# A graph network on one core: scatters written out, chunks counted by fours, 52 gathers in the front

## The chip, the core and the metric

The kernel runs on one core of a Trainium2 chip. The core has TensorE (matmuls; its weight loads are shown as PEld), VectorE (DVE in the profile), ScalarE (ACT), GpSimd (POOL) and SyncE (SP), which run side by side and meet at semaphores, and 16 DMA engines that serve the queues of SyncE, ScalarE and GpSimd. The metric is the device time of one execution, in microseconds; the median of several runs is compared.

## What is computed

N = 3125 nodes with D = 256 numbers each, E = 50000 edges sorted by `dst`. Two residual blocks follow each other: a graph attention network of two layers, and one step of a gated graph network.

```python
h = relu(layernorm(x))
z = einsum('ni,hoi->nho', h, W1)                  # 4 heads of 64
alpha = segment_softmax(leaky(es[src] + ed[dst]), dst)
m = segment_sum(alpha * z[src], dst)              # first aggregation
z2 = elu(m) @ W2.T
x = x + segment_sum(alpha2 * z2[src], dst)        # second aggregation
h = relu(layernorm(x)); h = batch_norm(h)         # mean and variance over the nodes
a_in  = segment_sum((h @ W_in + b_in)[src] * edge_weight, dst)       # third aggregation
a_out = segment_sum((h @ W_out + b_out)[dst] * edge_weight_n2, src)  # the edges backwards
x = x + gated step of (a_in, a_out, h)
```

`dst` is drawn as 3125 times the square of a uniform number, so low nodes have more edges than high ones.

## The kernel before, in words

**Chunks and items.** The edges lie in EC = 392 chunks of CH = 128, and the nodes in NT = 25 tiles of TN = 125. An item is a chunk together with one tile that it touches; where a chunk reaches over a tile boundary it gives two items. There are NI = 416 items (392 plus 24 boundaries). `find` works out on VectorE, for each item, its tile (`tcol`), its chunk (`jcol`) and the chunk's place in a ring of R = 52 (`slot`). `fetch` (GpSimd) loads the edge rows of the items, `split` takes their parts on VectorE, and `spread_rows` (GpSimd) writes small tables to DRAM and reads them back on one partition, from where the engines load them into registers, 13 items at a time (`numbers`, L915).

**Aggregation.** For each chunk GpSimd gathers the 128 rows `z[src]` of 1 KB by one indirect DMA into the ring (`gather`, L1699). For each item VectorE makes a 128 x 125 selection matrix, TensorE multiplies it with the gathered rows, and VectorE adds the product onto the tile in `acc` (`add_item`, L931). In the first aggregation (`aggregate_heads`) VectorE and ScalarE scale the rows for the heads before. `landed` (L925) makes an engine wait, at every fourth item n, for the gathers of chunks n to n + 3. `ring_turn` (L906) makes GpSimd wait, at every fourth chunk from the 52nd on, until the items that may use the old content of the place are done (item n + 3 - R + NT).

**The edges backwards.** `Matches` finds for each edge the weights of equal edges, and `back_at`, `back_w` say for each chunk to which cells of the dense table `back` its 128 weights go. SyncE first fills `back` with zeros (43 DMAs of 1 MB, `clear_back`). `send_back` (L1469) then writes the weights by one indirect DMA per chunk (a scatter). It goes in halves of 28: two copies bring the half into `stage_bp` and `stage_bw`, and a loop over registers runs the rounds of 56. There are three parts: 168 chunks in the front, 168 between the first and the second aggregation, and 56 behind the second.

**Order on GpSimd.** Sort keys and cells; `spread_rows` with 16 gathers after its first DMAs and 16 after its second (`ahead`, AHEAD = 32); `firsts_out`, which reads four small columns back and waits for them; the wait for the clearing (`s_zero`) and the cells; 168 scatters; the gathers of the first aggregation from the 33rd on; 168 scatters; all gathers of the second; 56 scatters; then the third aggregation. GpSimd takes no part in the fences that divide the stages of the other engines.

**Order on the others.** Front with the projection; `edge_softmax` of layer 1 (52 groups of 8 items, whose rows `row_local` and `row_other` SyncE loads four groups ahead); first aggregation, before which VectorE sets `acc` to zero; second projection and softmax; second aggregation; layer norm and batch norm, whose results go to `h_tab` in five parts, each in three pieces: rows 0 to 64 from SyncE, the other two from ScalarE (`store_part`). SyncE then waits for all scatters (`s_sent`) and loads the first two blocks of `back` (`block_load`, L1853) for the third aggregation.

## Time and profile before

| | |
|---|---|
| median of 3 runs | 2402.15 us (2401.11 to 2407.02) |
| the profiled execution | 2397.64 us, span 2395.9 us |
| TensorE, weight loads | 1646.1 us (69% of the span), 1182.8 us (49%) |
| VectorE | 1519.9 us (63%) |
| ScalarE | 412.6 us (17%) |
| GpSimd | 1658.3 us (69%) |
| granted TensorE clock | 0.788 of full speed on average, 0.99 from 1711 to 2300 us |
| DMA | 342.26 MB, 143 GB/s over the span |

The page shows the busy time of each engine, the span in 40 slices, the DMA queues and the costliest groups of instructions. The timeline shows the instructions of an engine in order, and behind each, in square brackets, how long the engine had been idle and what ended that (`<-`); "issue" stands for nothing that the profile shows. q0 is GpSimd's DMA queue, q1 SyncE's, q10 ScalarE's.

### The profile page before, as it was taken

The numbers are of one execution on the slowest core, as the hardware profiler recorded it, in microseconds if no ns is written. First come the engines' busy times: TensorE is split into PE (matmuls) and PEld (weight loads), VectorE is DVE, ScalarE is ACT, GpSimd is POOL, SyncE is SP. The second block draws the span as 40 slices with busy tenths as digits, with TensorE's granted clock in tenths as the row PEclk, the third lists the DMA queues.
The fourth block names the chain that finished last, engine by engine and source line by source line (L and its number), as shares of the span: only waits on it lengthen the run. The fifth ranks groups of instructions, "written<-read, shape, count | busy, mean of one in ns | idle before, by whom it ended". The sixth has DMA issues, their size and how long they took to land. (4 is left out here: it accounts for less than half of the span.)

```text
span 2395.9 us, 38839 instructions
## 1 busy us (share of the span) xinstructions
PE 1646.1 (69%) x8812; PEld 1182.8 (49%) x8813; DVE 1519.9 (63%) x4441; ACT 412.6 (17%) x1747; POOL 1658.3 (69%) x1732
## 2 busy tenths in 40 slices
PE   4547763666666756464655555564599999999985
PEld 3326661343333334353443333343477877877852
DVE  5749987666666666587655555557555555555556
ACT  4200003554444454100000000002100000000013
POOL 3747777777777777777777777777476666666632
PEclk9655555778877778655777777777799999999999
DMA  8997850333333321595333333321555655556523
GB/s 341 320 378 158 160 99 17 94 100 101 100 102 102 102 80 29 150 229 144 105 105 105 106 106 106 105 85 45 158 195 178 202 168 198 187 174 202 167 90 121
DMA packets 135810, 342.26 MB, mean 143 GB/s; under 512 B 39040, under 2 KB 53470, under 8 KB 126897
## 3 DMA queue, kind: packets, MB, share of 16 engines
q1 hardware_dynamic: 60944, 172.61, 23.7%
q0 software_dynamic: 71664, 159.88, 23.0%
q10 hardware_dynamic: 3088, 8.56, 1.2%
q8 instruction: 34, 0.56, 0.1%
q14 instruction: 80, 0.66, 0.1%
HBM read 275.69 MB, written 65.22 MB: 142 GB/s over the span
## 5 line engine op out<-in xcount | busy, mean ns | idle before, releaser
L1700 POOL DMA_INDIRECT ring<-z_tab,chunk_ix x784 | 763.1, 973 | 243.4 <-issue 224.2
L1116 POOL DMA_INDIRECT ag_rowb<-h_tab,ag_ixb x416 | 400.8, 963 | 184.2 <-issue 114.8
L1486 POOL DMA_INDIRECT back<-stage_bw,stage_bp x392 | 404.8, 1033 | 133.1 <-issue 122.3
L935 DVE TENSOR_TENSOR acc<-acc,bank 125x261 f32 (+1 forms) x832 | 351.3, 422 | 146.9 <-PE bank L1083 140.2
L1083 PE MATMUL bank<-ring,ag_selb 128*125 x832 | 296.1, 515 | 206.1 <-DMA ring<-z_tab,chunk_ix 130.0
L1020 PE MATMUL bank<-ag_scl,ag_selb 128*125 128x261 f32 x832 | 300.9, 497 | 181.7 <-DVE acc L935 155.7
L2123 PE MATMUL bank<-hb,block_in 125*125 125x257 f32 (+2 forms) x1400 | 363.0, 380 | 19.6 <-DMA block_in<-back 19.6
L1083 PEld LDWEIGHTS bank<-ring,ag_selb 128*125 128x125 f32 x832 | 199.3, 254 | 302.9 <-issue 265.2
L1178 DVE TENSOR_TENSOR acc<-acc,bank 125x256 f32 x416 | 175.3, 421 | 230.2 <-PE bank L1211 229.1
L1020 PEld LDWEIGHTS bank<-ag_scl,ag_selb 128*125 128x125 f32 x832 | 176.2, 236 | 276.3 <-DVE ag_selb L984 181.0
L2123 PEld LDWEIGHTS bank<-hb,block_in 125*125 125x125 f32 (+2 forms) x1400 | 262.2, 187 | 63.3 <-DMA block_in<-back 20.5
L796 PE MATMUL bank<-s_part,es_shared 125*128 125x100 bf16 (+1 forms) x2496 | 157.8, 234 | 136.7 <-DVE es_e L778 53.9
L1211 PE MATMUL bank<-ag_rowb,ag_selb 128*125 128x256 f32 x832 | 239.4, 380 | 7.6 <-DMA ag_rowb<-h_tab,ag_ixb 7.2
L965 ACT ACTIVATE ag_scl<-ring,w_all 128x64 f32 x832 | 238.6, 334 | 0.0
L984 DVE TENSOR_SCALAR ag_selb<-col,dst_local 128x125 f32<-128x125 f32 x416 | 119.9, 288 | 148.0 <-issue 137.2
L796 PEld LDWEIGHTS bank<-s_part,es_shared 125*128 125x128 bf16 x2496 | 140.4, 124 | 147.1 <-issue 84.6
L1058 DVE TENSOR_SCALAR ag_selb<-col,dst_local,w_all 128x125 f32<-128x125 f32 x416 | 159.6, 385 | 68.5 <-issue 39.2
L1211 PEld LDWEIGHTS bank<-ag_rowb,ag_selb 128*125 128x125 f32 x832 | 153.7, 187 | 75.2 <-issue 48.4
L1166 DVE TENSOR_SCALAR ag_selb<-col,dst_local,dst_weight 128x125 f32<-128x125 f32 x416 | 148.2, 357 | 33.5 <-PE bank L1211 33.0
L988 DVE TENSOR_TENSOR ag_scl<-ring,w_all 128x128 f32<-128x128 f32 x416 | 118.9, 286 | 18.7 <-DMA ring<-z_tab,chunk_ix 18.5
L963 ACT ACTIVATE ag_scl<-w_all 128x5 f32<-128x5 f32 x416 | 81.7, 196 | 254.2 <-DMA ring<-z_tab,chunk_ix 160.9
L1391 PE MATMUL bank<-key_part,ident_h 98*128 98x512 f16 x198 | 87.6, 549 | 16.1 <-SPq L181 9.9
(328 smaller groups left out, 1672.9 us busy)
## 6 DMA issues: line engine op xcount, KB each, us to landing
block_in<-back SPq DMA_DIRECT2D x25, 1750.0 KB, 9.6
back<-w_all SPq DMA_DIRECT2D x42, 1024.0 KB
es_shared<-row_local SPq DMA_DIRECT2D x104, 256.0 KB
es_shared<-row_other SPq DMA_DIRECT2D x104, 256.0 KB
ring<-z_tab,chunk_ix POOLq DMA_INDIRECT x784
ag_rowb<-h_tab,ag_ixb POOLq DMA_INDIRECT x416, 3.4
back<-stage_bw,stage_bp POOLq DMA_INDIRECT x392
gate_tab<-base_res SPq DMA_DIRECT2D x25, 250.0 KB
```

Of the source, the lines that this page charges most:

```text
L796: nc.tensor.matmul(o, sel_o[0:TN, b, k * CH:(k + 1) * CH], s_part[:, m, 0:H * NT], start=(m == 0), stop=(m == 2))
L935: nc.vector.tensor_tensor(o, o, bank[k % 4][0:TN, 0:W], ALU.add).then_inc(s_added, 1)
L965: last = nc.scalar.activation(scaled[:, k % SEL, h * HID:(h + 1) * HID], ring_flat[:, bass.ds(at + h * HID, HID)], ACT.Copy, scale=w_all[: ...
L1020: nc.tensor.matmul(bank[k % 4][0:TN, 0:WA], sel[:, k % SEL, :], scaled[:, k % SEL, :], start=True, stop=True).then_inc(s_product, 1)
L1058: nc.vector.tensor_scalar(sel[:, k % SEL, :], col[:, 0:TN], it_d["local"][:, bass.ds(n, 1)], w_all[:, bass.ds(n, 1)], ALU.is_equal, ALU.mu ...
L1083: nc.tensor.matmul(bank[k % 4][0:TN, 0:W], sel[:, k % SEL, :], ring_flat[:, bass.ds(at, W)], start=True, stop=True).then_inc(s_product, 1)
L1116: nc.gpsimd.indirect_dma_start(rows[:, k % RB, 0:D], None, table, bass.IndirectOffsetOnAxis(ap=ix[:, k:k + 1], axis=0)).then_inc(s_rows[k ...
L1178: nc.vector.tensor_tensor(o, o, bank[k % BANKS][0:TN, 0:W], ALU.add).then_inc(s_added, 1)
L1211: nc.tensor.matmul(bank[k % BANKS][0:TN, 0:W], sel[:, k % RING, :], rows[:, k, 0:W], start=True, stop=True).then_inc(s_product, 1)
L1486: nc.gpsimd.indirect_dma_start(back, bass.IndirectOffsetOnAxis(ap=stage_bp[:, h, k:k + 1], axis=0), stage_bw[:, h, k:k + 1], None).then_in ...
L1700: nc.gpsimd.indirect_dma_start(ring[:, n % R, 0:D], None, table, bass.IndirectOffsetOnAxis(ap=chunk_ix[:, n:n + 1], axis=0)).then_inc(s_ro ...
L2123: last = nc.tensor.matmul(bank[4][0:TN, 0:HW], block_in[0:high, b, t * TN:(t + 1) * TN], hb[0:high, t * HW:(t + 1) * HW], start=first, sto ...
```

## The change

- `send_back` is written out: one scatter per chunk, straight from columns of `back_at` and `back_w`; the staging tiles, their copies and waits are gone, and one wait for all 392 scatters stands before `s_sent`. The parts keep their sizes (168, 168, 56).
- `find` makes a further number for each item, the group of four chunks that its chunk belongs to, plus one; it goes through DRAM into `it_d["lands"]`. In `aggregate_one` (second aggregation) SyncE waits for the gathers by groups of four and counts the groups in `s_fours`; TensorE loads, at every fourth item n, the number of item n + 3 into a register and waits for that count.
- The rows of the first four groups of the first softmax are issued from ScalarE's queue instead of SyncE's.
- AHEAD is 52: 16 gathers after the first DMAs of `spread_rows`, 36 after the second, ahead of `firsts_out`. `acc` is set to zero by GpSimd there, not by VectorE before the first aggregation.
- All three pieces of the stores to `h_tab` are issued from ScalarE.
- Temporary tiles share memory with others.

```diff
--- before.py
+++ after.py
@@ -376,7 +374,7 @@
         firsts_i = sb("firsts_i", [BP, 4], I32, front)
-        AHEAD = 2 * TURN
+        AHEAD = R
         zero = w_all[:, 0:RUN]
...
@@ -445,6 +444,9 @@
                 c(v.tensor_copy(slot_i[:], slot[:]))
+                c(v.tensor_scalar(slot[:], jcol[:], 0.25, -0.45, ALU.mult, ALU.add))
+                c(v.tensor_scalar(slot[:], slot[:], ROUND, ROUND - 1.0, ALU.add, ALU.subtract))
+                c(v.tensor_copy(four_i[:], slot[:]))
                 dve.drain().then_inc(s_j, 1)
...
@@ -502,6 +504,7 @@
                 pool.dma_start(slot_tab.rearrange("(p q) -> p q", q=IQ), slot_i[:]).then_inc(s_t, 16)
+                pool.dma_start(land_tab.rearrange("(p q) -> p q", q=IQ), four_i[:]).then_inc(s_t, 16)
                 pool.wait_ge(s_rw, 1)
...
@@ -509,9 +512,10 @@
                 between(0)
-                pool.wait_ge(s_t, 32)
+                pool.wait_ge(s_t, 48)
                 pool.dma_start(it["tiles"][:], tile_tab.rearrange("(o n) -> o n", o=1)).then_inc(s_tl, 16)
                 pool.dma_start(it["slots"][:], slot_tab.rearrange("(o n) -> o n", o=1)).then_inc(s_tl, 16)
+                pool.dma_start(it["lands"][:], land_tab.rearrange("(o n) -> o n", o=1)).then_inc(s_tl, 16)
                 pool.wait_ge(s_ed, 32)
...
@@ -728,11 +732,25 @@
                 def load(n, b, r):
+                    if layer == 1 and isinstance(n, int) and n < WAYS:
+                        return
                     sp.wait_ge(s_selected, n + 1)
-                staggered(sp, NG, ((load, 0),), ways=WAYS)
+                if layer > 1:
+                    staggered(sp, NG, ((load, 0),), ways=WAYS)
+                else:
+                    with sp.Fori(1, NG // WAYS) as i:
+                        for b in range(WAYS):
+                            load(i * WAYS + b, b, i)
+
+            if layer == 1:
+                @block.scalar
+                def _(act):
+                    for n in range(WAYS):
+                        nc.scalar.dma_start(rows_l[:, n, :], rows_of(row_local, n)).then_inc(s_rows[n], 16)
+                        nc.scalar.dma_start(rows_o[:, n, :], rows_of(row_other, n)).then_inc(s_rows[n], 16)
...
@@ -934,11 +952,11 @@
-        def aggregate_heads(block, scope, name, table, matches, late, table_read):
-
-
-            s_scaled_act, s_scaled_dve, s_sel, s_product, s_added, s_zeroed, s_turn = (
-                sem(name + k) for k in ("_half", "_use", "_sel", "_mm", "_add", "_z", "_turn"))
+        def aggregate_heads(block, scope, name, table, matches, late, s_zeroed):
+
+
+            s_scaled_act, s_scaled_dve, s_sel, s_product, s_added, s_turn = (
+                sem(name + k) for k in ("_half", "_use", "_sel", "_mm", "_add", "_turn"))
             HH = HEADS // 2
...
@@ -970,9 +988,6 @@
             def _(dve):
-                dve.wait_ge(table_read, 32)
-                nc.vector.memset(into, 0.0)
-                dve.drain().then_inc(s_zeroed, 1)
                 dve.wait_ge(s_zeroed, 1)
...
@@ -1044,6 +1060,12 @@
+            @block.sync
+            def _(sp):
+                for n in range(0, EC, 4):
+                    sp.wait_ge(s_rows[n % R // 4], 64 * ((EC - 1 - n % R) // R + 1) + n // R * 64 + 64)
+                    sp.sem_inc(s_fours, 1)
+
             @block.vector
...
@@ -1076,10 +1098,11 @@
                         places[0] = numbers(it_d["slots"], n, mybir.EngineType.PE, R - 1)
+                    if k % 4 == 0:
+                        pe.wait_ge(s_fours, pe.value_load(it_d["lands"][0:1, bass.ds(n + 3, 1)], min_val=1, max_val=EC // 4))
                     at = places[0][k % 13] * (D + 1)
                     pe.wait_ge(s_added, n + 1)
-                    landed(pe, n, k, r, 64 * ((EC - 1 - k) // R + 1))
                     nc.tensor.matmul(bank[k % 4][0:TN, 0:W], sel[:, k % SEL, :], ring_flat[:, bass.ds(at, W)], start=True, stop=True).then_inc(s_product, 1)
...
@@ -1231,11 +1254,11 @@
-        part1, part2, ROUNDS = 3, 6, EC // (2 * HALF_B)
+        part1, part2 = 168, 336
         GROUPS = EC // 4
         EARLY = GROUPS - len(STEPS) * (NI // R - 1)
-        assert EARLY * 4 >= part1 * 2 * HALF_B and EC * 4 - EARLY * 16 + 16 <= 1024 and EARLY * 16 <= 1024
+        assert EARLY * 4 >= part1 and EC * 4 - EARLY * 16 + 16 <= 1024 and EARLY * 16 <= 1024
...
@@ -1469,35 +1492,11 @@
-            s_stage, s_turn = sent[0:2]
-            s_free = sent[2:4]
-
             @block.gpsimd
             def _(pool):
-                def half(g, r, h, first_use):
-                    if not first_use:
-                        pool.wait_ge(s_free[h], r * (16 * HALF_B) + first * 16 * HALF_B)
-                    at = (g * 2 + h) * HALF_B
-                    nc.gpsimd.tensor_copy(stage_bp[:, h, :], back_at[:, bass.ds(at, HALF_B)]).then_inc(s_stage, 1)
-                    nc.gpsimd.tensor_copy(stage_bw[:, h, :], back_w[:, bass.ds(at, HALF_B)]).then_inc(s_stage, 1)
-                    pool.wait_ge(s_stage, r * 4 + (2 * h + 2 + first * 4))
-                    pool.sem_inc(s_turn, 1)
-                    for k in range(HALF_B):
-                        nc.gpsimd.indirect_dma_start(back, bass.IndirectOffsetOnAxis(ap=stage_bp[:, h, k:k + 1], axis=0),
-                                                     stage_bw[:, h, k:k + 1], None).then_inc(s_free[h], 16)
-
-                for h in range(2):
-                    half(first, 0, h, True)
-                if last - first > 1:
-                    with pool.Fori(1, last - first) as r:
-                        for h in range(2):
-                            half(r + first, r, h, False)
-
-            def all_sent(pool):
-                for h in range(2):
-                    pool.wait_ge(s_free[h], last * 16 * HALF_B)
-
-            return all_sent
+                for n in range(first, last):
+                    nc.gpsimd.indirect_dma_start(back, bass.IndirectOffsetOnAxis(ap=back_at[:, n:n + 1], axis=0),
+                                                 back_w[:, n:n + 1], None).then_inc(s_back, 16)
...
@@ -1750,10 +1749,11 @@
                         pool.wait_ge(flow.s_stored[0], 32)
-                    for n in range(part * TURN, (part + 1) * TURN):
+                    for n in range(part * TURN, AHEAD if part else TURN):
                         gather(z_tab, n)
                 spread_rows(pool, ahead)
+                nc.gpsimd.memset(acc[0:TN, :], 0.0).then_inc(s_sums_clear, 1)
                 firsts_out(pool)
...
@@ -1761,8 +1761,8 @@
-        sent = [sem("back" + k) for k in ("_stage", "_turn", "_free0", "_free1")]
-        sent1 = send_back(block, 0, part1)
+        s_back = sem("back_sent")
+        send_back(block, 0, part1)
         fence(block)
...
@@ -1774,16 +1774,15 @@
         with ExitStack() as inner:
-            used1 = aggregate_heads(block, inner, "ag1", z_tab, Matches("bm2", EARLY, GROUPS), s_late, flow.s_stored[0])
+            used1 = aggregate_heads(block, inner, "ag1", z_tab, Matches("bm2", EARLY, GROUPS), s_late, s_sums_clear)
         fence(block)
             pool.wait_ge(s_late, 1)
-            sent1(pool)
-
-        sent2 = send_back(block, part1, part2)
+
+        send_back(block, part1, part2)
...
@@ -1888,23 +1887,16 @@
                 sp.sem_inc(s_turn_w, 1)
-                for i in range(PARTS):
-                    sp.wait_ge(s_n, 2 * PARTS + i + 1)
-                    store_part(sp, i, 0, 64)
                 sp.wait_ge(s_sent, 1)
+            send_back(block, part2, EC)
+
             @block.gpsimd
             def _(pool):
-                sent2(pool)
-
-            sent3 = send_back(block, part2, ROUNDS)
-
-            @block.gpsimd
-            def _(pool):
-                sent3(pool)
+                pool.wait_ge(s_back, 16 * EC)
                 pool.sem_inc(s_sent, 1)
...
@@ -1987,7 +1979,7 @@
                     act.wait_ge(s_n, 2 * PARTS + i + 1)
-                    for lo, hi in ((64, 112), (112, TN)):
+                    for lo, hi in ((0, 64), (64, 112), (112, TN)):
                         store_part(nc.scalar, i, lo, hi)
                 for i in range(2):
```

## Rows read from the trace of the kernel before

**Rows 1.** The page's costliest groups: line, engine, operation, tiles, count | busy, mean ns | idle before, releasers.
```profile
L1700 POOL DMA_INDIRECT ring<-z_tab,chunk_ix x784 | 763.1, 973 | 243.4 <-issue 224.2 <-DVE ag_scl L988 8.5 <-PE bank L1083 7.6
L1083 PE MATMUL bank<-ring,ag_selb 128*125 x832 | 296.1, 515 | 206.1 <-DMA ring<-z_tab,chunk_ix 130.0 <-issue 44.8 <-DVE ag_selb L1058 20.5
```

**Rows 2.** Timeline of GpSimd, 0 to 175 us: start, length, engine, line, operation [idle before <-releaser].
```profile
7.88 1.90 POOL L1585 MEMSET w_all<- 128x2048 f32 x1
...
104.58 1.06 POOL L1700 DMA_INDIRECT ring<-z_tab,chunk_ix  x1 [0.30 <-issue]
...
146.74 2.25 POOL L1321 DMA_DIRECT2D first_i<-first_tab  x4
174.76 0.20 POOL L1481 COPY stage_bp<-back_at 128x28 int32<-128x28 int32 x1 [25.77 <-DMA back<-w_all]
```

**Rows 3.** The same, 213 to 444 us: a seam, the loop's return, gathers 52 and 56.
```profile
213.00 0.98 POOL L1486 DMA_INDIRECT back<-stage_bw,stage_bp  x1 [0.82 <-POOL stage_bw L1482]
...
328.77 1.10 POOL L1486 DMA_INDIRECT back<-stage_bw,stage_bp  x1 [3.87 <-issue]
...
435.15 0.94 POOL L1700 DMA_INDIRECT ring<-z_tab,chunk_ix  x1 [0.89 <-DVE ag_scl L988]
...
443.64 0.95 POOL L1700 DMA_INDIRECT ring<-z_tab,chunk_ix  x1 [3.79 <-DVE ag_scl L988]
```

**Rows 4.** Timeline of VectorE, 66 to 406 us: end of `find`, first softmax, first aggregation.
```profile
66.50 0.17 DVE L447 CAST id_slot_i<-id_slot 104x4 int32<-104x4 f32 x1
...
175.84 0.49 DVE L767 TENSOR_SCALAR es_shared<-es_shared,part 128x1024 bf16<-128x1024 bf16 x1 [20.72 <-DMA es_shared<-row_other]
...
181.52 0.48 DVE L767 TENSOR_SCALAR es_shared<-es_shared,part 128x1024 bf16<-128x1024 bf16 x1
...
398.31 5.50 DVE L974 MEMSET acc<- 125x6525 f32 x1 [7.25 <-issue]
...
405.33 0.29 DVE L984 TENSOR_SCALAR ag_selb<-col,dst_local 128x125 f32<-128x125 f32 x1 [1.53 <-issue]
```

**Rows 5.** DMA queues, 128 to 156 us: packets, MB, share of 16 engines.
```profile
q1 hardware_dynamic: 1187, 8.66, 75.0%
q0 software_dynamic: 1186, 2.89, 26.5%
```

**Rows 6.** Timeline of GpSimd, 881 to 1712 us.
```profile
881.76 1.00 POOL L1700 DMA_INDIRECT ring<-z_tab,chunk_ix  x1 [0.30 <-issue]
...
1039.43 1.06 POOL L1486 DMA_INDIRECT back<-stage_bw,stage_bp  x1 [2.77 <-issue]
...
1112.69 0.99 POOL L1700 DMA_INDIRECT ring<-z_tab,chunk_ix  x1 [0.30 <-issue]
...
1602.91 0.95 POOL L1700 DMA_INDIRECT ring<-z_tab,chunk_ix  x1 [0.30 <-issue]
...
1683.98 0.97 POOL L1486 DMA_INDIRECT back<-stage_bw,stage_bp  x1 [0.30 <-issue]
1711.74 0.92 POOL L2067 DMA_INDIRECT base_spare<-h_tab,first_i  x1 [26.79 <-POOLq L162]
```

**Rows 7.** Timeline of VectorE in the second aggregation: additions of items 0, 39, 388 and 415.
```profile
1139.20 0.42 DVE L935 TENSOR_TENSOR acc<-acc,bank 125x257 f32 x1 [0.23 <-PE bank L1083]
...
1173.62 0.41 DVE L935 TENSOR_TENSOR acc<-acc,bank 125x257 f32 x1
...
1608.10 0.42 DVE L935 TENSOR_TENSOR acc<-acc,bank 125x257 f32 x1 [3.78 <-PE bank L1083]
...
1631.12 0.42 DVE L935 TENSOR_TENSOR acc<-acc,bank 125x257 f32 x1 [0.21 <-DVE acc L935]
```

**Rows 8.** Register loads by line: engine, operation, count, ns min/median/max, first and last start.
```profile
L1708 PEldq TENSOR_LOAD <-disorder x1: 945/945/945, 57.2 to 57.2; - x1
L1708 PEldq FUSED_REGOPS  x1: 178/178/178, 58.2 to 58.2; - x1
...
L916 PEldq TENSOR_LOAD <-dst_slots x32: 1100/3103/3123, 1129.9 to 1618.0; - x32
```

**Rows 9.** Timeline of SyncE's queue: the first two block loads.
```profile
1704.98 3.07 SPq L1854 DMA_DIRECT2D block_in<-back  x2
```

21 lines of the change are left out of this document (10 added, 11 removed).

## The prediction

> **What bounds the kernel now.** I read the page first, then the timeline of GpSimd, then that of VectorE at the places where the two meet. There TensorE, VectorE and GpSimd are busy 69, 63 and 69% of the span, so no engine as a whole is the bound. Nearly all of GpSimd's time is indirect DMAs [rows 1]: each takes about 0.95 to 1.0 us, and 0.3 us lie between two, so a gather costs 1.25 us and a scatter 1.27. The timeline shows that they form one row without a hole from 176 to 1685 us: 168 scatters, the other gathers of the first aggregation, 168 scatters, 392 gathers of the second aggregation, 56 scatters [rows 2, 3, 6]. The reader should look for the places where this row is not the last to arrive. There are four. (a) Before its first scatter GpSimd sits idle 25.77 us for the clearing of `back` [rows 2]. (b) In the same time VectorE sits idle 20.72 us for the first row loads, which stand behind the clearing on SyncE's queue [rows 4]. (c) At gather 56 of the first aggregation GpSimd waits 3.79 us for VectorE [rows 3]: the ring is full, and the items set the pace; its waits for VectorE are 8.5 us in all [rows 1] and lie at the start, so from about there to its end the first aggregation is chained from VectorE's start through the gathers. (d) After the last scatter it idles 26.79 us [rows 6]; there VectorE's layer norm and the stores of `h` set the end. The second aggregation is GpSimd's: 490.2 us for 391 steps is 1.254 us each [rows 6], and its waits for a free ring slot are 7.6 us in all [rows 1].
>
> **The change, part by part** (all against the profiled run of 2397.64 us).
>
> *Find and split.* Three more small VectorE operations stand in `find` ahead of the fetch of the edge rows. By the steps of that function (104 rows of 4 numbers, 0.2 us each; the last is in [rows 4]) this is 0.6 us, and it is on the path, since `split` waits for the fetched rows. Cost 0.6. The two small DMAs for `lands` cost GpSimd 0.57 us each, as its others do ([rows 2]: 2.25 for four), and it has cover there.
>
> *Twenty more gathers, and the memset, in GpSimd's front.* 20 x 1.25 = 25.0 us, 1.1 for the DMAs, and the memset of 6525 numbers at the price of the one of 2048 (1.90 us, [rows 2]) = 6.1. Together 32.2 against 25.77 idle. `firsts_out` then waits for its four transfers, which stand in the queue behind 36 gathers. Now they are issued at 146.7; they would be at about 180. If they land 5 to 15 us later, the first scatter starts at 187 to 197 instead of 176 (behind the first two copies, [rows 2]). From there on 20 gathers fewer (25.4) and the cheaper scatters (8.8, next part) come off, so GpSimd is ready for gather 52 at 435 - 34.2 + 11 to 21 = 412 to 422, where it stands at 435.15 now [rows 3]. What it must meet is the ring's limit, 443.6 less VectorE's own gain (6), one group later: 437.6 against a ready time of 417 to 427. So this part gains nothing by itself; it is the cover for the next ones. If it failed by more than 10 us, each further one would come off the forecast.
>
> *The memset off VectorE.* It runs from 398.3 to 403.8, alone between two fences, and the items start behind it [rows 4]. ScalarE, GpSimd and TensorE are ready. Gain 5.6 by its own length, 7.1 if the 1.5 us between the fence and it go too; I take 6. By (c) it carries through to the end of the first aggregation.
>
> *Scatters written out.* The seam between two halves is two copies and a wait: 1.3 us from the end of one scatter to the start of the next instead of 0.3 [rows 3], so 1.0 too much; the second scatter after the loop's first return has 3.87 and 2.77 us ahead of it [rows 3, 6]. In the first 168 that is 5 x 1.0 + 3.6 = 8.8 (hidden, see above). In the second 168: 1.0 at the start (the same copies behind gather 391, [rows 6]), 5 x 1.0, and 2.5 = 8.5 us, and here GpSimd has no slack, since the second aggregation follows its gathers. The forms of a scatter from the staging tile and from the whole array might cost differently; I know of no reason, so between 0 and 10, I take 8.5. The gathers of the second aggregation thus begin 6 + 8.5 = 14.5 us earlier. They then reach the ring's limit (gather 52) at about 1163.5, when items 0 to 27 have to be multiplied. Items start near 1133 and take 0.88 us each there now (1139.2 to 1173.6 for 39, [rows 7]), which just allows it; 0 to 3 us may be lost.
>
> *Chunks counted by fours.* Now item n waits for chunk n, though it uses an earlier one: each tile boundary makes an item more, 24 over the run. In the end 24 items stand undone behind the last gather. The last gather starts at 1602.91, the first addition that depended on it is at 1608.10, the last one at 1631.12 [rows 6, 7]. From the reference (dst goes as the square of a uniform number) the last tile has 50000 x (1 - sqrt(0.96)) = 1010 edges, 8 chunks, so chunks 388 to 391 belong to items 412 to 415. They come at 1608.3 and 0.85 us apart: the end is at 1610.9. Gain 20.2. TensorE pays for it with a register load for every four items. The load of one word took 0.945 us there, with a check of 0.178 behind it [rows 8], so 1.25 us with the seams, 104 times, 130 us. It hides in the wait for gathers, of which TensorE has 130.0 us, and in issue ahead of the array; where it doesn't, see the second rival. The Trainium skill ("Runtime: NRT & Kernel Launch", section on instruction fetch mechanics) gives about 200 ns per register for such a load; by it the 104 would be 21 us and no rival at all. The trace disagrees for one word: 0.945, and 1.1 or 3.1 us for thirteen.
>
> *First rows on ScalarE's queue.* They pass the clearing, but share the engines with it. Between 128 and 156 us the two queues in use moved 1187 and 1186 packets [rows 5], one to one. Taken so for three queues (a round of 0.28 + 0.10 us for clearing and gathers, which is these rows' share of 28 us on 16 engines by their packets, and 0.08 for a 2 KB row packet at the same bytes per us), 70 KB per us go to the rows: item group 0 (512 KB) lands at about 166, group 1 at 174, group 2 at 180, against VectorE's reads at 175.84 and, for group 2, 181.52 [rows 4]. The fourth group comes at 184, when the clearing has ended at 177 rather than 174.5, since rows and 20 more gathers move beside it. VectorE needs 3.25 us per group, so only the last of these counts: gain 0.6. Bounds: -3 (the clearing is held up more) to +10 (group 0's 10 us kept). The Trainium skill speaks against this part ("DMA: Bandwidth & Descriptors", on arbitration): each DMA engine goes round its queues by packet, so another queue brings no bandwidth. The rows agree with that; it would leave only the order to gain from.
>
> *Stores of `h` all from ScalarE, block loads freed.* Each of ScalarE's five turns grows by a DMA of 0.6 us inside VectorE's 2.9 us per part; the last adds 0.6. SyncE's block loads, at 1704.98 now [rows 9], would wait for the scatters alone. But these come later relative to VectorE: GpSimd's last scatter is at 1685.0 [rows 6], less 14.5 and 2 for its seams = 1668.5, and with about 3 us to land and 3.1 for the two issues SyncE is done at 1674.6. VectorE's chain, which SyncE's stores follow to 1704.98 and the two block loads to 1708.05 [rows 9], would let the stage end there less 34, at 1674. A tie; I take 1 us off.
>
> **Sum:** -0.6 + 0.6 + 6 + 8.5 + 20.2 - 1 = 33.7 us. The third aggregation and the gates behind it are untouched. 2397.64 - 34 = 2364 for a run like the profiled one, which lay 4.5 us under the median of the runs; 2402.15 - 34 = 2368.
>
> **The rivals.** *Rows early* (12%): what ScalarE's queue gains is kept, 10 us more: 2358. For it the wait of 20.72 us [rows 4]; against it the shared packets.
> *TensorE becomes the bound of the second aggregation* (7%, slower). If its register loads don't hide, its time is 296 (busy, [rows 1]) + 83 (32 loads of 13 words, [rows 8]) + 130 = 509 us from 1133, so items end at 1642 instead of 1631: 2402 + 11 = 2413. If the stalls also keep the granted clock at its lower level, 1.2 GHz, the matmuls' share grows and the end moves by tens of us more. It decides above 1.11 us per item, (1596 - 1133)/416. Against it: the array works off items already issued during a load.
> *The tail is not saved* (15%): TensorE and VectorE keep up with the gathers but not with 1.13 items per chunk at the end, or the stage behind waits for the last scatters: 20 us less, 2388.
> *A scatter written out costs the same per round* (8%), or the front delays GpSimd beyond its cover: 8.5 us less, 2376.
>
> **How the numbers follow.** The forecast has 58%, with a range of its own of 2360 to 2378. The range reaches to the early rows and to the unsaved tail: 2352 to 2391, a few us beyond these two for the bounds of the smaller terms, and leaves the slower rival outside. What 3 or 5 runs can tell from no change is about 0.3%, 7 us. Faster: all but the slower rival and a combination of losses, 90%; same 3%; slower 7%.
>
> **What would show it.** The added lines of GpSimd without a copy between scatters and no pause of 3 us; gather 52 waiting for VectorE; the first item near 399 instead of 405; the second aggregation's first gather near 1098 and its last near 1588, the last addition 8 to 9 us behind it instead of 28. Wrong: a wait of GpSimd for TensorE in the second aggregation, TensorE idle ahead of its register loads, or the first scatter after 200 us.

## The result, and the profile after

The kernel after took 2392.49 us (median of 5 runs, 2389.41 to 2392.98) where the kernel before took 2403.85 on the same chip (2401.11 to 2408.12): a ratio of 0.9946, with a 95% interval of 0.9932 to 0.9961. Measured twice more on other chips, it gave 0.9961 (0.9947 to 0.9974) and 0.9949 (0.9936 to 0.9963). The change is worth 8 to 13 us, some 11. Forecast were 34 (range 11 to 50): right in sign, and a third of the size. One execution of the kernel with three edits and 32 gathers, further down, took 3644 us instead of 2383 and is left out of its ratio.

The profiled executions tell where the rest went. The table cuts the run into links, each from the start of one row to the start of another, so that early noise doesn't hide late changes. Two profiles of the kernel before stand beside three of the kernel after.

| link, us | before | after | change | forecast |
|---|---|---|---|---|
| VectorE begins to split the edge rows | 86.0, 86.1 | 88.3, 87.9, 90.4 | +2.8 | +0.6 |
| to the issue of the first rows | 70.3, 71.1 | 72.0, 71.2, 69.6 | +0.2 | 0 |
| to the read of the 52nd row group | 187.6, 189.3 | 192.6, 193.8, 190.0 | +3.7 | -0.6 |
| to the first addition of the first aggregation | 64.8, 64.8 | 57.8, 57.4, 57.8 | -7.1 | -6 |
| to its last gather | 473.0, 471.9 | 474.1, 474.0, 473.3 | +1.3 | 0 |
| to the first gather of the second (168 scatters) | 230.9, 231.4 | 226.8, 228.9, 227.6 | -3.4 | -8.5 |
| to its last gather | 490.2, 489.6 | 489.9, 490.1, 489.7 | 0 | 0 |
| to the last scatter | 81.1, 80.9 | 82.6, 81.3, 81.4 | +0.8 | -2 |
| from the last gather to the last addition | 28.2, 28.6 | 6.9, 6.8, 6.6 | -21.7 | -20.2 |
| from the last scatter to the third aggregation's first indirect DMA | 27.8, 27.2 | 20.9, 21.8, 20.5 | -6.5 | -17.5 |
| from there to the end | 684.1, 687.8 | 685.8, 687.5, 686.1 | +0.5 | 0 |

Its links, without the one of the last addition, which runs beside the scatters, add up to 7.7 us, which is what lies between the profiled executions (2395.9 and 2400.1 us against 2390.9, 2393.9 and 2386.4). The two of the kernel before lay 1 to 6 us under the medians, so 7.7 and the 11 of the medians don't contradict each other; the 3 us between them are in no link.

From here on the rows are those of the profile with the span of 2390.9 us. First the page's groups of the kernel after that answer to [rows 1], and the scatters: line, engine, operation, tiles, count | busy, mean ns | idle before, releasers.

```profile
L1699 POOL DMA_INDIRECT ring<-z_tab,chunk_ix x784 | 762.7, 973 | 257.1 <-issue 224.2
...
L1498 POOL DMA_INDIRECT back<-back_w,back_at x392 | 405.6, 1035 | 143.2 <-issue 143.2
...
L1106 PE MATMUL bank<-ring,ag_selb 128*125 x832 | 293.2, 510 | 184.0 <-SPq L1067 117.0
```

TensorE now waits for SyncE's count (117.0) where it waited for the gathers (130.0). GpSimd's row is as dense as before.

The front, from the timelines of GpSimd and of VectorE of the kernel after, against [rows 2, 4]:

```profile
173.10 0.94 POOL L1699 DMA_INDIRECT ring<-z_tab,chunk_ix  x1 [0.30 <-issue]
174.03 5.56 POOL L1756 MEMSET acc<- 125x6525 f32 x1
179.51 2.26 POOL L1344 DMA_DIRECT2D first_i<-first_tab  x4
194.57 1.05 POOL L1498 DMA_INDIRECT back<-back_w,back_at  x1 [12.81 <-issue]
```

```profile
173.37 6.51 DVE L785 TENSOR_SCALAR es_shared<-es_shared,part 128x1024 bf16<-128x1024 bf16 x1 [13.47 <-DMA es_shared<-row_other]
...
181.81 0.49 DVE L785 TENSOR_SCALAR es_shared<-es_shared,part 128x1024 bf16<-128x1024 bf16 x1 [1.16 <-DMA es_shared<-row_other]
...
188.99 0.49 DVE L785 TENSOR_SCALAR es_shared<-es_shared,part 128x1024 bf16<-128x1024 bf16 x1 [3.72 <-DMA es_shared<-row_other]
...
193.18 0.49 DVE L785 TENSOR_SCALAR es_shared<-es_shared,part 128x1024 bf16<-128x1024 bf16 x1 [0.88 <-DMA es_shared<-row_other]
```

Two things are to be seen. The four row groups are read at 173, 182, 189 and 193 us, where they were read at 175.8, 177.1, 181.5 and 184.8 before: the first is earlier and the fourth, which counts, 8.4 us later. And an operation that takes 0.49 us took 6.51, until GpSimd had cleared the sums (174.03 to 179.59). The lines behind it show that VectorE then waited for the rows of groups 1, 2 and 3 all the same (1.16, 3.72 and 0.88 us).

The end, from the timeline of all engines of the kernel after, against [rows 6, 7, 9]:

```profile
1601.53 0.95 POOL L1699 DMA_INDIRECT ring<-z_tab,chunk_ix  x1 [0.30 <-issue]
...
1608.41 0.42 DVE L953 TENSOR_TENSOR acc<-acc,bank 125x257 f32 x1 [0.21 <-DVE acc L953]
...
1684.13 0.97 POOL L1498 DMA_INDIRECT back<-back_w,back_at  x1 [0.30 <-issue]
...
1693.47 0.80 SPq L1853 DMA_DIRECT2D block_in<-back  x2
...
1705.04 0.92 POOL L2059 DMA_INDIRECT base_spare<-h_tab,first_i  x1 [19.94 <-POOLq L161]
```

The last addition is 6.9 us behind the last gather. But the last scatter is where it was (1684.13 against 1683.98), it has landed only at 1693.4, when SyncE loads its blocks, and the next stage starts 11 us later still. What holds it is not in the timeline, since it is no busy instruction; it is in the view of one source line, the end of the block, where each engine has an instruction that the view calls DRAIN. Its rows for GpSimd's and SyncE's queues, first of the kernel before, then of the kernel after (count, ns min/median/max, first and last start):

```profile
L2018 POOLq DRAIN  x1: 8873/8873/8873, 1691.8 to 1691.8; - x1
...
L2018 SPq DRAIN  x1: 7/7/7, 1709.1 to 1709.1; - x1
```

```profile
L2010 POOLq DRAIN  x1: 8873/8873/8873, 1693.5 to 1693.5; - x1
...
L2010 SPq DRAIN  x1: 7/7/7, 1694.5 to 1694.5; - x1
```

GpSimd is held for 8.87 us at the end of its block. In the kernel before that ended at 1700.6, 8.5 us ahead of SyncE, and cost nothing; in the kernel after it ends at 1702.4 and is the last link.

### The profile page after: what moved, and what is told of

Its sections match the earlier page's. It is cut to its first block and busy times, and to the rows that moved or that the text cites. A ratio compares the mean times of both kernels' runs of the same rounds, so it can differ in the third digit from the quotient of the medians.

```text
span 2390.9 us, 39169 instructions
## 1 busy us (share of the span) xinstructions
PE 1647.7 (69%) x8812; PEld 1182.1 (49%) x8813; DVE 1520.3 (64%) x4443; ACT 412.1 (17%) x1747; POOL 1659.2 (69%) x1707
## 5 line engine op out<-in xcount | busy, mean ns | idle before, releaser
L1498 POOL DMA_INDIRECT back<-back_w,back_at x392 | 405.6, 1035 | 143.2 <-issue 143.2
L1106 PE MATMUL bank<-ring,ag_selb 128*125 x832 | 293.2, 510 | 184.0 <-SPq L1067 117.0
L1106 PEld LDWEIGHTS bank<-ring,ag_selb 128*125 128x125 f32 x832 | 195.8, 250 | 281.4 <-issue 244.4
L1201 DVE TENSOR_TENSOR acc<-acc,bank 125x256 f32 x416 | 175.3, 421 | 232.0 <-PE bank L1234 230.9
L814 PE MATMUL bank<-s_part,es_shared 125*128 125x100 bf16 (+1 forms) x2496 | 157.6, 234 | 140.9 <-DVE es_e L796 57.8
L1080 DVE TENSOR_SCALAR ag_selb<-col,dst_local,w_all 128x125 f32<-128x125 f32 x416 | 152.7, 368 | 68.6 <-issue 37.0
```

Of the source, the lines that this page charges most:

```text
L814: nc.tensor.matmul(o, sel_o[0:TN, b, k * CH:(k + 1) * CH], s_part[:, m, 0:H * NT], start=(m == 0), stop=(m == 2))
L1080: nc.vector.tensor_scalar(sel[:, k % SEL, :], col[:, 0:TN], it_d["local"][:, bass.ds(n, 1)], w_all[:, bass.ds(n, 1)], ALU.is_equal, ALU.mu ...
L1106: nc.tensor.matmul(bank[k % 4][0:TN, 0:W], sel[:, k % SEL, :], ring_flat[:, bass.ds(at, W)], start=True, stop=True).then_inc(s_product, 1)
L1201: nc.vector.tensor_tensor(o, o, bank[k % BANKS][0:TN, 0:W], ALU.add).then_inc(s_added, 1)
L1498: nc.gpsimd.indirect_dma_start(back, bass.IndirectOffsetOnAxis(ap=back_at[:, n:n + 1], axis=0), back_w[:, n:n + 1], None).then_inc(s_back, 16)
```

## The experiments

Each ratio is to the kernel before, run on the same chip; the kernel after stands at 0.9946, 0.9961 and 0.9949, taken as 0.995. Differences of 2 to 3 us between two of these ratios are within their intervals; there the trace is the evidence.

**Repeats.** The two kernels once more, unchanged.

> The kernel after, unchanged, on the chip of the next three runs: to set them against it there, and to see how far two profiles of one kernel lie apart. Expected: a ratio to the kernel before of 0.9946 again (0.993 to 0.996). In the profile: VectorE starts to split the edge rows between 86 and 91 us; the stage behind the second aggregation ends about 20.9 us behind the start of the last scatter.

> The kernel before, unchanged, for a second profile of it. In the first, VectorE split the edge rows at 86.04 us; in five profiles of kernels with the change this was 88.3 to 90.6 us, of which the three new operations are 0.6. Theory 1: the rest of these 2 to 4 us is spread between executions: the second profile has it anywhere from 86 to 90 us. Rival: it belongs to the change: 86 us again. The same for the spans: 2396 us at the first, which lay 4.5 to 6 us under the medians.

> The kernel after, unchanged, on the chip of the next three, to set them against it there. Expected: a ratio to the kernel before of 0.9954 (0.994 to 0.997; it was 0.9946 and 0.9961).

The ratios of the kernel after were 0.9961 and 0.9949. The second profile of the kernel before had a span of 2400.1 us, 4.3 more than the first, nearly all of it in the third aggregation and behind it; it began to split at 86.05 us. So the later split belongs to the change: theory 1 fell for it, and held for the spans. The kernel before with the fours alone, below, had 87.0: 0.9 of the 2 to 4 us go with the three operations. The rest lies at least in part behind the fetch: the second profile of the kernel before and the first of the kernel after both issued it at 68.8 us, and split at 86.05 and 88.34. Its cause is open.

**The end of the stage.** First (`e1`), let SyncE wait for the scatters itself:

```diff
...
-                sp.wait_ge(s_sent, 1)
+                sp.wait_ge(s_back, 16 * EC)
...
-            @block.gpsimd
-            def _(pool):
-                pool.wait_ge(s_back, 16 * EC)
-                pool.sem_inc(s_sent, 1)
```

> The kernel after the change, with one edit: SyncE itself waits for all scatters before it loads the first two blocks; GpSimd no longer waits for them, so it reaches the end of its block, and the 8.87 us that it is held there (last scatter over at 1685.1, its wait over at 1693.5, held until 1702.5 in the kernel after), right behind its last scatter. Theory 1: the end of the layer-norm stage is bound by GpSimd's row (last scatter, landing, 8.87 us), and the 8.87 us don't depend on the landing: GpSimd is through at about 1694.2, SyncE with its two loads at 1694.5, the stage ends near 1694.9 instead of 1702.7, and the time falls by 8 us, to about 2384.5. Rival 1: GpSimd is held until its transfers have landed and 8.87 us more: no change (within 1 us). Rival 2: the stage's end does not set the time of what follows: no change in the time although the stage ends earlier.

The end of the block and the timeline of GpSimd in that kernel:

```profile
L2004 POOLq DRAIN  x1: 29587/29587/29587, 1665.1 to 1665.1; - x1
```

```profile
1681.29 0.97 POOL L1498 DMA_INDIRECT back<-back_w,back_at  x1 [0.30 <-issue]
1697.29 0.92 POOL L2053 DMA_INDIRECT base_spare<-h_tab,first_i  x1 [15.03 <-POOLq L161]
```

From the last scatter to the third aggregation it is 16.0 us instead of 21: 5 of the 8 us of theory 1, so GpSimd's hold was the last link, but not all of it runs beside the landing; it ended at 1694.7, 12.4 us behind the last scatter's end. Rival 1 fell. Rival 2 fell in the trace: from the third aggregation's start to the end it is 686.1 us, as in the others. The time (0.9945, interval 0.9928 to 0.9962) doesn't show the 5 us; in the combinations below the link is again 15.6 to 17.6 us.

Second (`e6`), the counting by fours alone, on the kernel before (its diff is that of the change for `find`, `spread_rows` and `aggregate_one`).

> The kernel before, with the counting by fours alone (and the shared memory it needs). Theory 1: the last addition of the second aggregation comes some 7 us behind the last gather instead of 28, but the stage behind it then ends with GpSimd, which is through 8.5 us before SyncE in the kernel before (1700.6 against 1709.1): the gain is 8.5 less 0.6 for the three operations, 8 us, a ratio of 0.9967. Rival, my forecast's own working: 20 us, a ratio of 0.992. A third: the fours gain nothing, 1.000.

The end of the block in that kernel:

```profile
L2032 POOLq DRAIN  x1: 8873/8873/8873, 1698.1 to 1698.1; - x1
...
L2032 SPq DRAIN  x1: 7/7/7, 1699.1 to 1699.1; - x1
```

0.9987 (0.9977 to 0.9998): 3 us, where theory 1 had 8. The last addition came 6.9 us behind the last gather, 21.5 earlier than before, and GpSimd's first indirect DMA 20.0 us behind its last scatter: as theory 1 has it, GpSimd had become the last link (held until 1707.0, SyncE at its end at 1699.1). That link is 7.5 us shorter than before, but the last scatter was 4.5 to 5.6 us later (1689.6 against 1685.1 and 1684.0), so the third aggregation began at 1709.6 against 1712.4 and 1711.7. The forecast's 20 us fell.

**The front.** The clearing of the sums on VectorE again, once where it was (`e3`), once at the start of the softmax's stage, where VectorE waits for rows (`e9`):

```diff
-                nc.gpsimd.memset(acc[0:TN, :], 0.0).then_inc(s_sums_clear, 1)
...
+        @block.vector
+        def _(dve):
+            dve.wait_ge(flow.s_stored[0], 32)
+            nc.vector.memset(acc[0:TN, :], 0.0).then_inc(s_sums_clear, 1)
         with ExitStack() as inner:
             edge_softmax(block, inner, "es1", HEADS, 1, scans, (s_zero, 16 * CLEARS))
```

> The kernel after the change, with the clearing of the sums given back to VectorE, ahead of the first aggregation. In the kernel after, VectorE's first row operation of the first softmax took 6.51 us (usual: 0.49), exactly while GpSimd cleared the sums (5.56 us). Theory 1: that stall is hidden, since the rows of groups 2 and 3 land late anyway (VectorE waits 3.72 and 0.88 us for them): the softmax keeps its pace and end, the first aggregation begins 7 us later, and all behind it: about 2399.5. Rival: the stall is on the path and cost what the move had gained: the softmax ends 6 us earlier, the aggregation begins 1 us later: about 2393.5. Under both, the first row operation takes 0.5 us again if the two engines hinder each other.

> The kernel after, with the clearing of the sums on VectorE again, but at the start of the first softmax's stage, where VectorE waits some 12 us for the first rows. Theory 1: GpSimd's clearing had held VectorE for 6 us there, and 2 to 3.5 of them got through to the end of the softmax (52nd group read 192.6 us behind the issue of the rows, 189.1 when VectorE cleared the sums later); the 7 us that the move had gained stay. So 3 us less than the kernel after, a ratio of 0.9942; the 52nd group at 189 us behind the issue, and the first addition 58 us behind it. Rival: the stall was hidden and the difference was spread between executions: no gain, 0.9954.

Timeline of VectorE of the second of these:

```profile
160.19 5.50 DVE L1774 MEMSET acc<- 125x6525 f32 x1 [1.90 <-issue]
172.25 0.49 DVE L785 TENSOR_SCALAR es_shared<-es_shared,part 128x1024 bf16<-128x1024 bf16 x1 [6.56 <-DMA es_shared<-row_other]
```

In both the first row operation takes 0.5 us. That alone doesn't show that the 6.51 us had cost anything. In the two repeats of the kernel after, as in `e1` and, further down, `e12` and `e16`, no row operation is drawn out either: there GpSimd clears the sums while VectorE waits for the rows of group 1. The first repeat, from the timeline of all engines:

```profile
172.22 0.49 DVE L785 TENSOR_SCALAR es_shared<-es_shared,part 128x1024 bf16<-128x1024 bf16 x1 [13.55 <-DMA es_shared<-row_other]
...
174.78 5.55 POOL L1756 MEMSET acc<- 125x6525 f32 x1
...
180.76 0.49 DVE L785 TENSOR_SCALAR es_shared<-es_shared,part 128x1024 bf16<-128x1024 bf16 x1 [7.38 <-DMA es_shared<-row_other]
```

The link to the 52nd group was 189.1 and 188.8 us in `e3` and `e9`, and 190.0 to 193.8 in the six profiles in which GpSimd clears the sums beside 52 gathers and the scatters are written out, whether an operation was drawn out by 6 us (192.6) or none was (193.8). In all eight the 52nd group is read 159.4 to 159.7 us behind the fourth, and the fourth, in the six, waits for its rows. So the stall was hidden in the kernel after, behind the late rows; whether the clearing has a part in their lateness, 1 to 5 us, is open. The times agree. `e3` gave 0.9983, 7 to 8 us slower than the kernel after: the 7.0 us of the clearing came back in full, as its theory 1 (the stall is hidden) had it. `e9` keeps those 7 us (first addition 57.8 us behind the 52nd group) and gave 0.9958 (0.9943 to 0.9974), its rival's "no gain", though 3 us are not excluded.

The rows from SyncE again (`e4`), and fewer gathers in the front: `AHEAD = 2 * TURN`, which is 32 (`e5`), and 40 (`e8`).

> The kernel after the change, with the rows of the first four softmax groups issued from SyncE again, behind the clearing. In the kernel after they are issued from ScalarE at 160.3 us; VectorE reads group 3 at 193.2 us, where it read it at 184.8 before. Theory 1: on ScalarE's queue the rows take 30 us for 2 MB, since they go packet by packet against the clearing, against 20 more gathers and against the loads of groups 4 and 5; behind the clearing they would come group by group at the full rate: group 0 at about 176.5, group 3 read at 188.5 (the 6 us stall of VectorE stays), so the softmax and all behind it are 4.7 us earlier: about 2388. Rival (the one I forecast from): ScalarE's queue is worth something, and without it group 0 comes 3 to 10 us later than it does now: 2395 to 2402.

> The kernel after the change, with 32 gathers in the front instead of 52. Theory 1: the 20 gathers are what delays the first rows (their packets compete until 187 us) and the four small transfers, and GpSimd's wait of 14.7 us at gather 52 shows that they are not needed as cover. Without them group 3 is read near 180 instead of 193, the first scatter starts near 173 instead of 194.6, gather 52 is ready near 425.5, where VectorE frees its place at about 424: all behind is 12 us earlier: about 2380. Rival: the gathers are needed as cover, the rows come no earlier: GpSimd is 25 us less early at gather 52 against 14.7 us of slack there, so 3 to 10 us are lost: 2395 to 2402.

> The kernel after with 40 gathers in the front. With 52, VectorE read row group 3 at 32 to 34 us behind the issue of the first rows, with 32 at 25.0 us; with 32, though, GpSimd came 3.2 us late to gather 56 (38.1 us behind the first addition of the first aggregation instead of 34.9). Theory 1: in between both are had: group 3 at 28 to 30 us, gather 56 at 34.9: the time falls by 4 us against the kernel after, a ratio of 0.9937 (the kernel after had 0.9946 and 0.9961). Rival: the rows are late because ScalarE's queue shares with the clearing, whatever the gathers do: 33 us, no gain, 0.9954.

The first and the last row read of `e4`'s first four groups, then all but the second of `e5`'s, from VectorE's timelines:

```profile
186.60 0.49 DVE L771 TENSOR_SCALAR es_shared<-es_shared,part 128x1024 bf16<-128x1024 bf16 x1 [28.25 <-DMA es_shared<-row_other]
...
195.77 0.47 DVE L771 TENSOR_SCALAR es_shared<-es_shared,part 128x1024 bf16<-128x1024 bf16 x1
```

```profile
171.21 0.49 DVE L785 TENSOR_SCALAR es_shared<-es_shared,part 128x1024 bf16<-128x1024 bf16 x1 [11.69 <-DMA es_shared<-row_other]
...
181.68 0.49 DVE L785 TENSOR_SCALAR es_shared<-es_shared,part 128x1024 bf16<-128x1024 bf16 x1 [1.10 <-DMA es_shared<-row_other]
...
184.90 0.48 DVE L785 TENSOR_SCALAR es_shared<-es_shared,part 128x1024 bf16<-128x1024 bf16 x1
```

Theory 1 of `e4` fell: with 52 gathers in the front, the rows behind the clearing come even later (195.8, and 36.2 us behind their issue where the kernel after has 30.4 to 34.3). By that ScalarE's queue is worth 2 to 6 us in the trace. The time says little: 0.9967 (0.9954 to 0.998), but the six executions lie in two threes, near 2388.6 and near 2395.6 us, and the profiled one was the slowest. What delays the rows is the 20 gathers: without them group 3 is read at 184.9, as in the kernel before. `e5` gave 0.995 (0.9933 to 0.9967), no more than the kernel after. The first addition was 5 to 8 us earlier, and 3.2 of them were lost again, since GpSimd came late to gather 56 (38.1 us behind the first addition instead of 34.9); why the time shows none of the rest is open. The cover was needed in part: 14.7 us of slack, 25 us of gathers. With 40 it gave 0.9939 (0.9924 to 0.9954), gather 56 in time; that is 2 to 3 us better than the kernel after, within the noise. Group 3 was 23.0 us behind the issue of the rows, but these were issued 6 us later than elsewhere, and the timeline of all engines shows why: here the clearing falls on VectorE's last operations before the softmax. A cast that takes 0.25 us in the kernel after takes 5.92, and ScalarE issues the rows only behind it:

```profile
159.84 5.92 DVE L703 CAST s_part<-s_tab 125x100 bf16<-125x100 f32 x1
160.14 5.56 POOL L1756 MEMSET acc<- 125x6525 f32 x1
...
166.46 0.37 ACTq L752 DMA_DIRECT2D es_shared<-row_local  x1
```

This is the one profile in which the stall is on the path. In `e5` the clearing ran from 150.24 to 155.80, beside VectorE's fp32 operations, and none of them was drawn out.

**The scatters.** Alone on the kernel before (`e7`, the change's diff of `send_back`), and taken back out of the kernel after (`e12`, the same diff reversed).

> The kernel before, with the scatters written out alone. Theory 1: a pause of GpSimd behind the 113th scatter of a part, 2.8 to 3.9 us before and 5.3 to 6.4 after, was no cost of the loop: it takes up most of what the seams had cost. From the last gather of the first aggregation to the first of the second: 230.9 us before, 226.3 to 229.5 in the profiles with the scatters written out: the gain is 2.5 us (1.5 to 4.5), a ratio of 0.999. Rival, my forecast's own working: 8.5 us, a ratio of 0.9965.

> The kernel after, with the scatters in halves of 28 through the staging tiles again, nothing else. The kernel before with the written-out scatters alone was 8.4 us faster (5.5 to 11), though its row of scatters was only 2 to 3 us shorter between the two aggregations and 1 at the end. Theory 1: the scatters are worth their row: 3 to 4 us slower than the kernel after on this chip. Rival 1: they are worth 8.5 us wherever they stand, as forecast: 8.5 us slower. In the profile, from the last gather of the first aggregation to the first of the second: 231 us instead of 228.

`e7` gave 0.9965 (0.9953 to 0.9977), 8.4 us by the ratio. `e12` gave 0.9976 (0.9963 to 0.9989), 4.9 us by the medians and 6.5 by the ratios slower than the kernel after beside it. The link from the last gather of the first aggregation to the first of the second was 229.6 us in `e7` and 231.3 in `e12`; all profiles in halves have 230.9 to 232.7, those written out 226.3 to 229.6. So the row is worth 3.5 us there, 1 us in the last part, and the time shows 5 to 8. By the row theory 1 of both is right (it had 2.5 and 3 to 4 us); `e7`'s time has the rival's number, `e12`'s lies between the two. In `e7` the other 4 us lie in the front (the last packet of the clearing of `back` ended at 172.2 us, at 174.1 and 176.6 in the two of before) and behind the last scatter. Whether these belong to the scatters stays open.

Of the 8.5 us that the seams should have given, the pause took the rest. The timeline of GpSimd of the kernel after, second part, where [rows 6] has 2.77 before the scatter at 1039.43:

```profile
1033.79 0.97 POOL L1498 DMA_INDIRECT back<-back_w,back_at  x1 [0.30 <-issue]
1040.10 0.97 POOL L1498 DMA_INDIRECT back<-back_w,back_at  x1 [5.33 <-issue]
```

It stands behind the 113th scatter of each row of 168, in every profile, in halves (with their copies between) as written out, so neither the loop nor a place in the code makes it. From the start of one scatter to the next it is 3.2 to 4.9 us in halves of 28 and 5.0 to 7.7 us written out. Two experiments ask what it hangs on. First (`e14`) `part1, part2 = 112, 336`:

> The kernel after, with the scatters parted 112, 224, 56 instead of 168, 168, 56, for one look at the pause of GpSimd that stood behind the 113th scatter of a row of 168 in all profiles (3.9 to 4.9 us in halves, 5.0 to 7.7 us written out). Theory 1: it comes with the number of scatters issued in one row: none in the first part, one behind the 113th of the second. Rival 1: it hangs on the scatter itself (its column, its data): behind the first of the second part and behind its 169th. Rival 2: it comes at multiples: behind the 113th and behind the 226th or not at all in between. The time is no test: the second part is 56 scatters longer, and about 70 us are added.

The 112 scatters of its first part have 0.3 us between them from first to last. In its second part, of 224, one pause, behind the 113th, and none after it:

```profile
1031.60 0.96 POOL L1498 DMA_INDIRECT back<-back_w,back_at  x1 [0.30 <-issue]
1038.03 0.96 POOL L1498 DMA_INDIRECT back<-back_w,back_at  x1 [5.47 <-issue]
```

Theory 1 held and rival 1 fell. Rival 2 was not tested: a row of 224 ends before a 226th scatter. The time of the single execution, 2462.18 us, was no test. Second (`e16`), four gathers between the scatters of the second part:

```diff
-                for n in range(EC):
+                for n in range(4, EC):
...
-        send_back(block, part1, part2)
+        send_back(block, part1, part1 + 100)
...
+            @block.gpsimd
+            def _(pool):
+                for s, count in used1:
+                    pool.wait_ge(s, count)
+                for b in range(2):
+                    pool.wait_ge(flow2.s_stored[b], 16 + 16 * ((NT + 1 - b) // 2))
+                for n in range(4):
+                    gather(z2_tab, n)
+            send_back(block, part1 + 100, part2)
             fence(block)
```

> The kernel after, with the first four gathers of the second aggregation put behind the 100th scatter of the second part. The row of 112 scatters had no pause, and that of 224 had one, behind its 113th. Theory 1: the pause comes behind 113 scatters with nothing but scatters between: gone here, the second part is 5 to 7 us shorter (from the last gather of the first aggregation to gather 4 of the second 227 us where the kernel after has 228 + 5), and the whole, whose last link is GpSimd, is 5.5 us faster than the kernel after: a ratio of 0.9928 (three measurements of the kernel after: 0.9946, 0.9961, 0.9949). Rival 1: the pause is behind the 113th scatter of the part, whatever stands between: no change, 0.9952. Rival 2: it is gone, but the second aggregation begins with a full ring and gives it back in waits of GpSimd for TensorE: 0.994.

```profile
1013.26 0.97 POOL L1498 DMA_INDIRECT back<-back_w,back_at  x1 [0.30 <-issue]
1014.53 0.98 POOL L1699 DMA_INDIRECT ring<-z_tab,chunk_ix  x1 [0.30 <-issue]
...
1019.74 1.00 POOL L1498 DMA_INDIRECT back<-back_w,back_at  x1 [0.30 <-issue]
```

The pause is gone. From the last gather of the first aggregation to gather 4 of the second it is 227.4 us, where the kernel after has 231.9, 234.4 and 233.2. Nothing of it is given back to TensorE: to the last gather of the second aggregation it is 712.4 us, against 716.7, 719.0 and 717.3. So theory 1 holds in the trace, and rival 2 falls there. The time is 0.9938 (0.9924 to 0.9951), 3 us better than the kernel after and rival 2's number; the interval doesn't tell 3 us from 5.5.

**Together.** SyncE waits, VectorE clears the sums while it waits for rows, and 40, 32 or 36 gathers in the front; then the last of these with the four gathers between the scatters.

> Three edits to the kernel after at once: SyncE waits for the scatters, VectorE clears the sums while it waits for the first rows, 40 gathers in the front. If the three losses that the runs showed are separate, their sum is 4.9 (end of the stage) + 6.5 (rows, stall of VectorE) = 11 us against the kernel after: a ratio of 0.9906 against the kernel before, about 2379 us where that takes 2402. Rival: GpSimd's row of gathers and scatters takes part of it (it is then the one that is late at gather 52): only 5 to 7 us, 0.993.

> The same three edits with 32 gathers in the front instead of 40. Rows earlier still (group 3 at 24 us behind their issue), but GpSimd 3 us late at gather 56, as with 32 gathers alone: 10 us against the kernel after, a ratio of 0.9912. Rival: with the clearing of the sums gone from GpSimd its first scatter comes earlier (181.4 before) and nothing is late: 13 us, 0.990.

> The kernel after, with SyncE waiting for the scatters, VectorE clearing the sums while it waits for the first rows, and 36 gathers in the front. With 40 the same three edits gave 0.9924, with 32 0.9921, and there GpSimd came 3.6 us late to gather 56; four gathers more are 5 us. Theory 1: at 36 GpSimd is in time (34.9 us from the first addition to gather 56) and the rows come as with 32: a ratio of 0.991. Rival: the two losses trade one for one and all three sizes are the same: 0.9922.

> The same edit on the kernel with SyncE waiting for the scatters, VectorE clearing the sums while it waits for the first rows, and 36 gathers in the front (0.9912). Theory 1: the pause is gone and the gain adds: 5.5 us more, a ratio of 0.989, 2374 us where the kernel before takes 2401. Rival: GpSimd no longer sets the end of the stage alone (it ended 16.7 us behind the last scatter, VectorE's and ScalarE's work 7 us before that), or the ring is full earlier: 2 us at most, 0.9905.

| kernel | median, us | before, us | ratio | 95% interval |
|---|---|---|---|---|
| three edits, 40 gathers (`e10`) | 2381.89 | 2400.55 | 0.9924 | 0.9909 to 0.9938 |
| three edits, 32 gathers (`e11`) | 2382.97 | 2400.55 | 0.9921 | 0.9906 to 0.9936 |
| three edits, 36 gathers (`e13`) | 2379.71 | 2401.11 | 0.9912 | 0.9899 to 0.9926 |
| the same and four gathers between (`e15`) | 2374.26 | 2398.82 | 0.9898 | 0.9883 to 0.9913 |

With 40 the gain against the kernel after is 6 us by the ratios, its rival's size where 11 were expected, but not for the rival's reason: gather 52 waited 4.26 us for VectorE, so GpSimd was not late. With 32 it is 7 us where 10 were expected, and GpSimd came 3.6 us late to gather 56. With 36 GpSimd was in time (34.75 us to gather 56) and the rows were as early as with 32 (group 3 at 186.1), as theory 1 has it; the times of the three sizes can't be told apart. Against the kernel after on the same chip (2388.61) it is 8.9 us faster. The four gathers between added 3.4 us by the ratios, which are of two chips; in the trace the link to gather 4 is 227.6 us instead of 233.4. The last kernel ran on the chip of `e16`, which took 2384.37: the three edits are worth 10.1 us there. In the last kernel the third aggregation starts at 1684.93, where the three profiles of the kernel after have 1705.0, 1706.4 and 1700.4:

```profile
1668.97 1.22 POOL L1498 DMA_INDIRECT back<-back_w,back_at  x1 [0.30 <-issue]
1684.93 0.92 POOL L2068 DMA_INDIRECT base_spare<-h_tab,first_i  x1 [14.74 <-POOLq L161]
```

It beats both kernels: 24.6 us under the kernel before, and some 12 under the kernel after by the ratios.

## Why the prediction was wrong, step by step

**What bounds the kernel.** Right that GpSimd's row is the chain from the first aggregation to the last scatter. The step that failed is (d), the "26.79 us" that GpSimd idles behind its last scatter, put down to VectorE's layer norm and the stores of `h` alone. I left "about 3 us to land and 3.1 for the two issues" of them and took the rest for slack. In them lie 6.8 us of landing and 8.87 us in which GpSimd is held at the block's end; its real slack was 8.5 us (7.2 in the second profile). So a tail shortened by 20 us could give no more than 8.5 plus what GpSimd's own row gained. By the links, 11 of the 26 us that are missing lie in this step, and 15 in GpSimd's row ahead of its last scatter, which the terms below had mis-sized. None of the signs of being wrong that I had named looked at the stage's end.

**Counted by fours.** The term itself was right: forecast 20.2 us at the last addition, measured 21.7, the last addition 6.9 us behind the last gather where 8 to 9 were forecast. The rival of TensorE as the bound fell with its price. I had bounded a register load by the one-word load in [rows 8], 0.945 us. The added ones, from the view of their line (the rows of TensorE's queue):

```profile
L1102 PEldq TENSOR_LOAD <-dst_lands x104: 296/300/313, 1134.0 to 1604.0; - x104
L1102 PEldq FUSED_REGOPS  x104: 151/151/170, 1134.4 to 1604.4; - x104
L1102 PEldq SEQ_ASSERT  x104: 18/18/18, 1134.7 to 1604.6; - x104
```

They take 0.30 us: 104 are 31 us, 49 with the two checks behind them, not 130. The Trainium skill ("Runtime: NRT & Kernel Launch", section on instruction fetch mechanics) says about 200 ns per register; it was nearer than the row that I set against it, if under the 0.30 us measured.

**The tail is not saved** (15%, 2388) was the rival that came nearest, in its second half: "the stage behind waits for the last scatters". It had the place right. That its time came within 5 us is in good part luck: it kept 14 us of gains in GpSimd's row, of which 1.7 came, and gave the tail nothing, where 6.5 of the 17.5 us forecast between the last scatter and the third aggregation's start came. I gave it too little because of the step on *stores of `h`*. Measured, landing took 8.4 us (9.3 and 8.0 in the repeats), the issues 0.8, and GpSimd's hold, beside them, 8.87.

**GpSimd's last scatter** was forecast 16.5 us earlier. By the links of the table it came out about level (2.8 + 0.2 + 3.7 - 7.1 + 1.3 - 3.4 + 0.8 = -1.7). These steps share this:
- *The memset.* Its term was right and low (7.1 for 6). It had a price that I had not named: on GpSimd it can stop VectorE. In the first profile of the kernel after it did for 6 us, hidden behind the late rows; in `e8` it did on the path, and the rows were issued 6 us late. The Trainium skill has the rule ("SBUF — State Buffer", section on the two separate sides): VectorE and GpSimd share one pair of ports, and a GpSimd operation and a VectorE operation in a 2-port perf mode hold it for a whole instruction, while the other blocks; an operation of VectorE with two inputs in SBUF meets it only against a GpSimd operation that reads SBUF. The trace agrees: 6.51 us instead of 0.49 for a bf16 tensor_scalar, 5.92 instead of 0.25 for a cast, and 0.33 as always for the fp32 operations with two inputs beside the memset in `e5`.
- *First rows on ScalarE's queue.* The mechanism was right, the sizes were off. Groups 0 to 3 were read at 173, 182, 189 and 193 us, where I had 166, 174, 180 and 184 for their landing. The rate was right (2 MB in some 30 us, 68 KB per us). But the rows were issued at 160.3, 4 us later than SyncE had issued them before (156.4); and the clearing, which I let end at 177, ended at 187 (187.6 and 181.5 in the repeats).

The queues of the kernel after from 165 to 186 us (packets, MB, share of 16 engines), where [rows 5] has two of equal packets and the step took three of equal ones:

```profile
q1 hardware_dynamic: 767, 3.79, 46.0%
q0 software_dynamic: 989, 2.42, 30.7%
q10 hardware_dynamic: 1036, 1.89, 24.4%
```

- *Scatters written out.* Forecast 8.5, measured 3.4 in their row. The step "the second scatter after the loop's first return has 3.87 and 2.77 us ahead" took a pause for a cost of the loop. It stays without a loop and grows. The sum "5 x 1.0 + 3.6 = 8.8" for the first 168 is 8.6; nothing hangs on it.
- *The last 56 scatters.* Forecast 2 us less, measured 0.8 more. In the mean of the profiles, which spread over 3 us, they take 1.2 us less written out (79.8 for 81.0 without the fours, 81.4 for 82.7 with them), but 1.7 more with the fours in either form. I had no term for that; where VectorE's layer norm starts earlier, beside the scatters, may be the reason, and is not shown.
- *Find.* Forecast 0.6; 0.9 in the kernel with the fours alone, 2.8 in the kernel after. The cause of the rest is open.
- *The rows of the softmax* came 3.7 us later where 0.6 less was forecast: the price of the 20 gathers, without which (`e5`) that link is 7.5 us shorter than in the kernel after.

**Twenty more gathers in the front.** Forecast: first scatter at 187 to 197, gather 52 with 10 to 20 us to spare. Measured: 194.6 and 14.7. Right; but their price stood elsewhere, in the rows' bandwidth, as `e5` showed, and with the clearing off GpSimd 4 of the 20 were enough.

## What to carry to other kernels

Idle time of an engine before a stage's end is slack only after its landing waits and its hold at the block's end are taken off; those stand in the view of the block's last line, not in the timeline, so look there before a tail is shortened. When a piece of work moves to an engine that has time, ask what it will hold shut and what is late then: bandwidth for the cover gathers, a shared port for the memset. An operation drawn out on one engine is a cost only where that engine isn't about to wait anyway: look at the waits behind it, and at a second profile. A pause that falls on a loop's return need not be the loop's: count where it falls in the other parts.
